# Moving a softmax scaling from GpSimd to VectorE, and turning q and k before the normalised rows

### Which function is being tuned?

```python
h = patches @ W_tok.T + b_tok                      # 2048 tokens, 192 wide
q, k, v = split(layernorm(h) @ W_attn + b_attn)    # 12 heads of 16
q, k = rope(q), rope(k)
att = softmax(where(causal, q @ k.T * 16**-0.5, -inf))   # 16 x 16 per image and head
h = h + (att @ v) @ W_proj + b_proj
t = rmsnorm(layernorm(h), norm_scale)
top_vals, top_idx = top_k(t @ gate_w.T + gate_b, 4)
comb = onehot(top_idx) * softmax(top_vals)         # weight of each expert
h = h + sum_e comb[:, e] * (swiglu(t @ mlp1_w[e].T + mlp1_b[e]) @ mlp2_w[e].T + mlp2_b[e])
```

### What was edited?

The two products that scale the exponentials by the inverse of their sum, one for each parity of the images, are made on VectorE in every step, where they were on GpSimd in the steps below 16. TensorE turns q and k of stage 2 before the normalised rows of stage 1 in each step, and ScalarE copies q's turned halves out before those of the normalised rows.

```diff
@@ TensorE, step
-                if tile(1) is not None:
-                    bank_free(("xnT_ready", seen(1, 1)), ("tT_ready", seen(5, 1)))
-                    turn_halves(tile(1), ps_xT, xn, "xn_ready", "xn_turned")
                 if tile(2) is not None:
                     bank_free(("qT_ready", seen(2, 1)), ("top_i_ready", seen(5, 1)))
                     turn_halves(tile(2), ps_qT, qk[:, 0:DIM], "qk_ready", "q_turned")
                     bank_free(("k_spread_ready", seen(2, 1)))
                     turn_halves(tile(2), ps_kT, qk[:, DIM:2 * DIM], "qk_ready", "k_turned")
+                if tile(1) is not None:
+                    bank_free(("xnT_ready", seen(1, 1)), ("tT_ready", seen(5, 1)))
+                    turn_halves(tile(1), ps_xT, xn, "xn_ready", "xn_turned")
@@ ScalarE, step
                     nc.scalar.activation(prob[:], sc2[:], ACT.Exp).then_inc(s["prob_ready"], 1)
+                if tile(2) is not None:
+                    move(tile(2), qT[:], ps_qT, "q_turned", "scores_done", "qT_ready")
                 if tile(1) is not None:
                     move(tile(1), xnT[0:HALF], ps_xT, "xn_turned", "v_done", "xnT_ready")
                 if tile(2) is not None:
-                    move(tile(2), qT[:], ps_qT, "q_turned", "scores_done", "qT_ready")
                     t = tile(2)
@@ VectorE, step
-                if n >= TILES:
-                    at(3, normalise)
+                at(3, normalise)
@@ GpSimd
-            def normalise(t):
-
-                pool.wait_ge(s["rinv_ready"], t + 1)
-                wait(pool, s["pT_ready"], t)
-                for i in range(2):
-                    G.tensor_tensor(p_pair[:, :, i], prob[:], rinv_own[:, i].unsqueeze(2).to_broadcast(
-                        [P, HEADS, SEQ]), ALU.mult).then_inc(s["p_pair_ready"], 1)
-
@@ GpSimd, step
-                if tile(3) is not None and n < TILES:
-                    normalise(tile(3))
```

### What did one profiled run look like?

The page is one execution under the profiler, slowest core; times in us unless marked ns, Lnnn a source line. Parts: engine busy times, 40 slices in busy tenths (PEclk is TensorE's granted clock), DMA queues, the critical chain, the costliest instruction groups (busy, mean ns, idle before and its releaser), DMA issues.

```text
span 470.7 us, 14650 instructions
## 1 busy us (share of the span) xinstructions
PE 432.4 (92%) x3878; PEld 384.4 (82%) x3879; DVE 293.1 (62%) x1018; ACT 312.6 (66%) x816; POOL 248.7 (53%) x290
## 2 busy tenths in 40 slices
PE   4888899999999679899999999999999999999990
PEld 3667677787777457789999999999999999999990
DVE  1556889888989965855555555655565555555560
ACT  1246887887788855547667766776676677667740
POOL 3223477787787767352424455555453535443553
PEclk9979999999999955999999999999999999999997
DMA  7344456666688734254333344443343334323323
GB/s 214 116 119 119 120 156 205 204 202 174 209 238 245 238 113 133 68 118 73 56 55 55 60 68 60 73 70 61 53 70 62 56 55 73 63 38 36 35 26 33
DMA packets 41722, 49.73 MB, mean 106 GB/s; under 512 B 6387, under 2 KB 32995, under 8 KB 41668
## 3 DMA queue, kind: packets, MB, share of 16 engines
q1 hardware_dynamic: 27028, 33.93, 26.5%
q0 software_dynamic: 14640, 15.16, 19.8%
HBM read 30.83 MB, written 18.23 MB: 104 GB/s over the span
## 4 chain that ended last, share of the span: by engine, by line
PE 69%; DVE 14%; issue 7%; ACT 3%; DMA 2%; POOL 1%; POOLq 1%; DVEq 0%; SPq 0%; ACTq 0%
PE bank L567 24%; PE bank L601 15%; PE bank L577 13%; PE bank L480 4%; PE bank L552 3%; PE bank L474 3%; PE bank L499 2%; PE bank L500 2%; DMA x_sb<-patches 2%; DVE pT L1135 2%; DVE rope_s L1076 1%; ACT p_spread L822 1%; DVE stats L1148 1%; DVE sc L1096 1%; DVE xn L1063 1%
## 5 line engine op out<-in xcount | busy, mean ns | idle before, releaser
L567 PE MATMUL bank<-rT,w_now 128*128 128x128 f32 x912 | 120.0, 282 | 2.0 <-ACT rT L822 2.0
L567 PEld LDWEIGHTS bank<-rT,w_now 128*128 128x128 f32 x912 | 110.7, 193 | 7.8 <-ACT rT L822 2.7
L860 ACT ACTIVATE k_spread<-bank,w_now 128x128 f32<-128x128 f32 x231 | 68.1, 372 | 57.5 <-PE bank L577 56.0
L1574 POOL DMA_INDIRECT out_rows<-x_sb,row_to x40 | 65.4, 1635 | 73.1 <-DVE x_sb L1264 33.3
L822 ACT ACTIVATE w_now<-w_sb 128x1158 f32 x77 | 89.9, 1170 | 13.9 <-ACT k_spread L860 6.5
L1241 DVE TENSOR_TENSOR v_sb<-bank,w_now 128x384 f32<-128x384 f32 x77 | 42.9, 558 | 78.2 <-PE bank L577 57.7
L601 PE MATMUL bank<-w_sb,p_spread 128*128 x474 | 84.4, 327 | 0.4 <-DVE x_sb L1264 0.3
L601 PEld LDWEIGHTS bank<-w_sb,p_spread 128*128 128x128 f32 x474 | 76.0, 190 | 1.4 <-issue 1.1
L1487 POOL DMA_INDIRECT routed_rows<-packet,row_i x64 | 64.2, 1003 | 17.8 <-issue 17.5
L1254 DVE SCALAR_TENSOR_TENSOR p_spread<-k_spread,v_sb 128x384 f32<-128x384 f32 x79 | 44.1, 559 | 33.5 <-ACT k_spread L860 30.0
L577 PE MATMUL bank<-rT,w_now 64*128 64x128 f32 x912 | 61.9, 282 | 0.0
(11 more groups left out here) (239 smaller groups left out, 670.2 us busy)
## 6 DMA issues: line engine op xcount, KB each, us to landing
x_sb<-patches SPq DMA_DIRECT2D x16, 384.0 KB
w_sb<-w SPq DMA_DIRECT2D x32, 192.0 KB
w_sb<-w SPq DMA_DIRECT2D x16, 288.0 KB
w_sb<-w SPq DMA_DIRECT2D x64, 48.0 KB
wtok_sb<-routed_rows SPq DMA_DIRECT2D x25, 106.0 KB
out_rows<-h SPq DMA_DIRECT2D x16, 96.0 KB
routed_rows<-zero_row SPq DMA_DIRECT2D x13, 106.0 KB
x_sb<-routed_rows SPq DMA_DIRECT2D x10, 106.0 KB, 2.1
```

The source lines that it names most:

```text
L567: last = mm(dst[:, c * P:(c + 1) * P], w[:, a:a + P], t[:, part, :], start=(start and c == 0), stop=(not start and c == ICH - 1))
L860: last = nc.scalar.activation(gate_act[b][:, a:a + P], ps_glu[b][:, a:a + P], ACT.Silu, bias=weights_of(j, buf)[:, GLU_B + c:GLU_B + c + 1 ...
L1574: G.indirect_dma_start(out=out, out_offset=bass.IndirectOffsetOnAxis(ap=row_to[:, b % NY:b % NY + 1].bitcast(U32), axis=0), in_=y_out[b % ...
```

### How long did it take before?

| | |
|---|---|
| Time, median of 3 runs | 470.49 us (470.0 to 473.22) |
| The profiled execution, its own time | 472.76 us |
| Its span in the profile | 470.7 us |
| PE busy | 432.4 us (92%) |
| PE weight loads busy | 384.4 us (82%) |
| VectorE busy | 293.1 us (62%) |
| ScalarE busy | 312.6 us (66%) |
| GpSimd busy | 248.7 us (53%) |
| Chain that ended last | PE 69%, DVE 14%, issue 7%, ACT 3%, DMA 2% |

### Faster or slower?

The edit cost 0.71% of the run time.

The kernel after takes 474.97 us (median of 14 runs, 473.79 to 477.02), the kernel before beside it 471.25 us (14 runs, 469.78 to 473.22). The ratio is 1.0071, with a 95% interval of 1.0052 to 1.0090: slower by about 3.3 us by that ratio (the two medians lie 3.7 us apart). The profiled execution of after took 475.49 us, and its span is 473.3 us.

The account below looks back on a forecast made before the run. TensorE and VectorE were taken as nearly full in the first stage's steady steps. The larger of two delays, 0.3 us in 12 steps, added 3.6 us, some perhaps absorbed early, giving 474.0 us, range 469.0 to 478.0.

Parts of the forecast that it names:

- The lost hiding: First stage's steady steps: turns of q and k hid ScalarE's 0.38 us copy of xn; now nothing would hide it.
- The delay of xn's turn: TensorE, steady steps: 0.60 us of q and k turns fill 0.19 to 0.53 us idle; xn turned 0.07 to 0.41 us later.
- The 0.3 us that the prediction took: First stage: the larger of TensorE's and VectorE's delays, taken as 0.3 us a step for 12 steps, 3.6 us.
- VectorE's products: VectorE, ahead of the rotary products: two at 0.351 us, 0.70 us into 0.50 us idle; alone about 0.20 us longer a step.
- The two delays side by side: Each steady step: TensorE's and VectorE's delays lie side by side, so the larger counts; 0.3 us a step taken.
- ScalarE's order: ScalarE, steady steps: the copy of xn also stands behind that of q; no separate size given.
- GpSimd's freed time: GpSimd loses its two products; it is not on the chain, so what it gains brings nothing.
- The prediction's way to the other side: Turns wholly in idle time, GpSimd's earlier work shortening VectorE's waits: some 0.3 us in 13 steps, 466.5 us; over 1% faster, chance 0.1.
- The first steps: Latency-bound first steps may absorb some of the 3.6 us loss; no size given for the part absorbed.

### Why was the prediction right, and where steps of it were off?

The prediction was 474.0 us, with a range of 469.0 to 478.0 us and a chance of 0.52 for a change within 1%. Measured were 474.97 us, 0.71% above the kernel before. The direction and the mechanism were right; the sizes came out near in part by luck, as said below.

**The main cause** is TensorE's new order. Turning q and k ahead of the normalised rows xn delays xn's turn, and with it ScalarE's copy and all that TensorE does behind the copy. With this order and ScalarE's alone, and the two products left on GpSimd, the kernel took 475.68 us, 1.0083 of before (interval 1.0043 to 1.0123), and a steady step was 9.42 us against 9.17 us. That is the whole of a regular step's growth in the full change, which is also 9.42 us.

**The lost hiding: forecast, and shown.** The prediction said that the turns of q and k used to run while ScalarE copied xn's turn, and that nothing would hide the copy any more. After the change TensorE stands idle for 0.55 us in each regular step, until 0.10 us after the copy's end, where there was 0.08 us of gap before. With ScalarE's copies back in their old order and only q turned ahead of xn, k behind it, the gap was 0.30 us, where with both ahead it was 0.52 us, and ten steps took 93.18 us in place of 94.31 us.

**The delay of xn's turn: forecast, and too large for a regular step.** The earlier turns fill the time in which TensorE waited for xn; over ten steady steps this wait was 2.6 us, and it is gone. The prediction set the 0.60 us that these turns last against the idle 0.19 to 0.53 us, and had xn turned 0.07 to 0.41 us later, 0.41 us where the idle time is 0.19 us. In such a step xn's turn started 1.05 us after the start of the value products (the attention weights times v, which come before the turns) and now starts 1.27 us after it, 0.22 us later. The turns of q and k start 0.80 us after it, so they had about 0.25 us of wait to fill, and they hold TensorE for 0.47 us up to the start of xn's turn, not for their 0.60 us. Another 0.03 us lies in the copy, and together they are the 0.25 us that the step grew by. The 0.3 us that the prediction took lay between its bounds without being worked out from them; that it is near 0.25 us is in part luck.

**VectorE's products: mechanism right, size wrong.** Two products at 0.351 us were summed to 0.70 us, against 0.50 us of idle time, so VectorE alone was to lengthen a step by 0.20 us. They occupy 0.53 to 0.54 us, from the start of the first to the start of the next instruction. With the products moved and both orders left as they were, ten steps grew by 0.33 us, 0.03 us each on average (a regular step by 0.05 to 0.11 us), and the time by a ratio of 1.0024 whose interval, 0.9994 to 1.0055, holds no change. The Trainium skill, "Vector Engine (DVE) Microarchitecture Reference", section 5.2, gives 1.0417 ns a column and about 75 ns an instruction after queue overlap, from which 192 columns would take an estimated 0.275 us. The trace agrees: the second product starts 0.27 us after the first.

**The two delays side by side: forecast, and shown.** The larger was to count, not the sum. With the order alone VectorE sat idle for 0.74 us ahead of the rotary products in a regular step; with the products on it as well, 0.33 us; a regular step is 9.42 us both times. So the wrong size of VectorE's term did no harm to the sum.

**ScalarE's order: named, and worth little.** The prediction said that the copy of xn also stands behind that of q. Putting it ahead again, with the rest of the change in place, made the step 9.38 to 9.41 us in place of 9.42 us. The copy of q starts before xn's turn has ended and holds the next one up for only 0.26 us (110.99 to 111.25 us), and xn's turn ends at 111.16 us. The Trainium skill, "ScalarE: Activation LUTs", section "What ACT_TABLE_LOAD costs", says that ACTIVATEs one behind the other overlap by about 93 ns. The trace agrees: 0.36 us of length against 0.26 us from start to start.

**GpSimd's freed time: forecast as worthless, and shown for a regular step.** GpSimd loses 14.4 us of work, and with TensorE's new order a regular step is the same with the products on it and off it. The prediction's way to the other side, by which this time and a free place for the turns would have saved some 0.3 us in each of 13 steps, didn't come.

**The first steps: forecast to absorb some of the loss, and they didn't.** 12 steps of 0.3 us made the 3.6 us, some of which the latency-bound first steps might absorb. From the first rotary product to the sixth, four steps can be compared, with the granted clock at 1.00 in both kernels: 4.91 us became 5.35, 7.23 became 7.40, 9.25 became 9.69 and 8.63 became 8.78, 1.20 us in all. With the products alone the first and the third of them are 4.92 and 9.25 us, with the order alone 5.35 and 9.69 us. In these two TensorE didn't wait for xn, so the turns of q and k found nothing to fill, and the whole time from their start to that of xn's turn, 0.43 to 0.44 us, was lost. The 1.20 us and the 2.23 us of the ten steady steps make 3.43 us, which is about the 3.3 us of the ratio; the step from the third product to the fourth stays out, as the granted clock differs there (below). So that 3.6 us came near 3.3 us rests in part on two misses that offset each other: 0.3 us was too much for a steady step, and the loss of the first steps was taken for smaller than that of the others.

### What carries over to other kernels?

When an engine takes its work in a fixed order, moving independent work ahead of a late input fills the wait for that input, but what the wait doesn't hold delays the input, and the same work may be what covers the round trip behind it. Set the two against each other, from start to start: here the turns of q and k took 0.47 us and the wait held about 0.25 us, so xn's turn came 0.22 us later; q's turns alone (0.26 us) left it where it was. In two of the first steps there was no wait, and 0.44 us was lost in each. Put ahead only as much as the wait holds, and leave the rest behind. When work moves onto another engine, compare its length from start to start with the idle time ahead of the next wait there: 0.54 us into 0.50 us cost 0.03 us a step on average.

### What did the runs show of the hardware?

TensorE's granted clock in the first steps differs between profiles, and it blurs the comparison of times. The windows view over 20 to 42 us, for the kernel before:

```profile
20.00:42.00 22.00, 17.98 (x133) 13.70 (x132) 12.39 (x36) 11.63 (x31) 5.30 (x9) 0.84 0.42 121
```

For the kernel after:

```profile
20.00:42.00 22.00, 16.68 (x142) 12.04 (x144) 14.89 (x43) 13.58 (x35) 4.72 (x7) 1.00 0.48 141
```

For the change with ScalarE's order of before:

```profile
20.00:42.00 22.00, 17.57 (x109) 13.53 (x108) 10.68 (x31) 8.99 (x25) 3.43 (x5) 0.77 0.29 87
```

The column ahead of the last two is the granted clock. In the kernel before, TensorE had sat idle for 0.92 us ahead of the value products at 31.30 us; these took 1.51 us and the embedding behind them 4.21 us. In the kernel after, the wait ahead of them at 32.32 us was 1.18 us, and they took 0.86 and 2.22 us. From 32 to 36 us the granted clock is 0.50 in the one, which is the lower level, 1.2 GHz, and 1.00 in the other, 2.4 GHz. From the start of the value products to the end of the embedding it is 5.65 us (31.30 to 36.95) in the one and 3.01 us (32.32 to 35.33) in the other, so the profile of the kernel before lost about 2.6 us there that the profile after didn't lose. The 2.6 us between the two spans are therefore no measure of the change. The wait ahead of these products alone doesn't tell when the clock falls: it was the longer one in the kernel after, where the clock stayed. The sixth rotary product started at 54.24 and 56.58 us in the two profiles that kept the full clock in this stretch, and at 57.39 to 61.20 us in the four that didn't. The runs of one kernel differ too: of those of the kernel before that ran beside the experiments, three with a mean granted clock of 0.957 over the span took 473.4 to 474.73 us, and one with 0.968 took 469.57 us. Where in the span their clocks fell isn't shown, since each kernel has one profile here. The Trainium skill, "TensorE: Matmul & The Clock Gate", section "What's actually happening", calls the number of matmuls at the low clock at a kernel's start run-variable; no run here counts them.
